# Two of eight experts for each token: from all experts for all tokens to tiles of chosen rows, planned on the chip

## The chip, the cores and the metric

One Trainium2 chip, eight NeuronCores, each with its own four of 32 sequences and no exchange between cores. The metric is the time on the device in microseconds of the slowest core. Engines are named as in the profile: PE is TensorE, DVE VectorE, ACT ScalarE, POOL GpSimd, SP SyncE.

## What is computed

Gated slot attention over x (32 sequences, 256 tokens, 128 wide), added to x and normalised; then a layer with causal softmax attention (16 heads of 8) and a mixture of experts; added and normalised again. All in float32. The part that the change touches:

```python
gate_logits = nx @ gate_W                                  # 8 experts
topk_vals, topk_idx = jax.lax.top_k(gate_logits, 2)
gate_w = jax.nn.softmax(topk_vals, axis=-1)
dense_gates = jnp.sum(one_hot(topk_idx, 8) * gate_w[..., None], axis=-2)
for e in range(8):
    h = gelu(einsum('bsd,fd->bsf', nx, fc1_w[e]) + fc1_b[e])      # 128 -> 512
    y = einsum('bsf,df->bsd', h, fc2_w[e]) + fc2_b[e]             # 512 -> 128
    moe_out = moe_out + y * dense_gates[..., e:e + 1]
```

Only two of the eight gates of a token are not zero.

## The kernel before

A core has four batches (sequences) of 256 tokens, as two token tiles of 128 (T = 2). The work of batch n has three parts: A (slot attention), B (softmax attention, and the router at its end) and M (experts). One list, SCHEDULE, gives the order of all steps of all parts. Each engine has its own function for a step and walks through the list in that order, so on each engine the steps stand in a fixed queue, and semaphores tie the engines together. A step such as `B2.s3` is batch 2, step s, unit 3. The steps `W0` are warm-up matmuls on a constant.

Steps that matter here: `x1c` and `nht` (statistics and transpose of the normalised input; the root of the variance is made on POOL), `pqk` (projections; SP then copies q and k, cut into three bfloat16 parts, to stacked partitions, twelve DMAs), `sc` (12 units of scores for the maxima), `mt`, `s` (12 units of scores, with an exp each on ACT), `av`, `tr`, `at`, `pr2`, `nh2` (attention's output, second normalisation, its transpose nx2T), `lg` (router logits, top 2 on DVE), `gate`, `gt` (softmax of two, gates as a 256x8 table, its transpose).

Experts before, batch m: 16 units `up` (m, u), each half an expert: two matmuls of 128x128 weights with the 256 columns of nx2T into one of two banks; DVE adds the bias into `hx`; `gelu` on ACT for a whole expert, 1024 columns; `b2` adds the gated second bias; 16 units `down`, each one expert and one token tile: four matmuls of 128 columns, and DVE multiplies by the gate's column and adds to `acc`. `end0` and `end1` normalise and SP stores. All weights (`fc1s`, `fc2s`, 2 MB each) are loaded once into SBUF. M0 stands in the list among A3 and B1, M1 among B2 and B3, the first ups and most downs of M2 among B3, and M3 stands alone at the end. A logical float32 matmul is two instructions of PE in the profile; nearly all matmuls are recorded at the helper's line L507.

## Time and profile before

| | us |
|---|---|
| three runs | 480.44, 484.31, 512.84; median 484.31 |
| the profiled execution: span of the slowest core (core 2) | 478.4 |
| spans of all eight cores | 465.0 to 478.4 |
| PE busy | 407.6 (85% of the span) |
| DVE, ACT, POOL busy | 269.6, 150.4, 87.2 |

The span runs from the first to the last instruction of a core. The median of the three runs is 5.9 us above it. The granted clock of PE, on average over the span, is 0.858 of full speed on this core and 0.858 to 0.892 on all.

### The profile page before, as it was taken

Reading aid. Unit: us, or ns where it says so; the run is one execution under the profiler, and the core shown is the slowest. Engines: PE = TensorE matmul, PEld = TensorE weight load, DVE = VectorE, ACT = ScalarE, POOL = GpSimd, SP = SyncE. Lnnn points to the kernel's source line nnn. Section 1 sums busy time; section 2 is a strip of 40 time slices with the busy share of each in tenths; the row PEclk is TensorE's granted clock in tenths of the full one; section 3 lists DMA queues with packets and bytes.
Section 4 is the critical chain, followed back from the end, with each engine's and each line's share of the span. In section 5 each row is a group of like instructions: output and inputs, shape, how many; then the busy total and the mean of one; then the engine's idle time right before and its main releaser. Section 6 shows DMA issues by size and latency. Waiting matters only on the chain.

```text
span 478.4 us, 6554 instructions; the slowest of 8 cores (465.0 to 478.4 us)
## 1 busy us (share of the span) xinstructions
PE 407.6 (85%) x2588; PEld 301.4 (63%) x2588; DVE 269.6 (56%) x717; ACT 150.4 (31%) x198; POOL 87.2 (18%) x125
## 2 busy tenths in 40 slices
PE   5869999878999995782999997649888999987995
PEld 5628787855977453371657677525655576787685
DVE  0357655366668124674466447736954277766853
ACT  1771201053110336131003671111370226912420
POOL 5661302281120213220010110700000000000000
PEclk9999975899799667686559999965995599999999
DMA  7000000003820000025000000250050000000000
GB/s 162 25 1 1 1 1 0 1 22 105 275 47 1 2 12 0 0 24 44 0 1 0 3 1 1 27 51 1 2 66 2 1 3 13 1 1 1 11 1 11
DMA packets 11098, 11.09 MB, mean 23 GB/s; under 512 B 892, under 2 KB 10300, under 8 KB 10812
## 3 DMA queue, kind: packets, MB, share of 16 engines
q1 hardware_dynamic: 11068, 10.68, 11.2%
q8 instruction: 20, 0.33, 0.3%
q14 instruction: 10, 0.08, 0.1%
HBM read 6.90 MB, written 0.52 MB: 16 GB/s over the span
## 4 chain that ended last, share of the span: by engine, by line
PE 70%; DVE 13%; DMA 6%; SPq 4%; issue 3%; ACT 2%; POOL 1%; POOLq 0%; DVEq 0%; ACTq 0%
PE ps L507 66%; DMA Qst_attn<-parts_attn 4%; DVE hx L1199 4%; SPq L477 2%; SPq L475 2%; DMA arena<-arena 1%; PE ps L632 1%; DVE arena L924 1%; DMA k_proj<-in_k_proj 1%; PE ps L584 1%; DVE arena L912 1%; DVE arena L934 1%; DVE nmax_attn L1108 1%; DMA Qst_attn<-mT_attn 1%; DVE nh_attn L891 1%
## 5 line engine op out<-in xcount | busy, mean ns | idle before, releaser
L507 PE MATMUL ps<-arena 128*128 128x128 f32 (+11 forms) x578 | 88.8, 322 | 9.7 <-DMA arena<-arena 3.1
L507 PEld LDWEIGHTS ps<-arena 128*128 128x128 f32 (+4 forms) x578 | 61.7, 182 | 23.7 <-issue 13.7
L1199 DVE TENSOR_SCALAR hx<-ps,fc1bs 128x256 f32<-128x256 f32 x128 | 55.0, 478 | 20.2 <-PE ps L507 20.0
L507 PE MATMUL ps<-fc2s,hx 128*128 128x128 f32 (+1 forms) x536 | 66.3, 280 | 0.0
L507 PEld LDWEIGHTS ps<-fc2s,hx 128*128 128x128 f32 (+1 forms) x536 | 63.6, 196 | 0.5 <-issue 0.2
L507 PE MATMUL ps<-nx2T_attn,fc1s 128*128 128x256 f32 x192 | 53.4, 423 | 0.3 <-DVE hx L1199 0.3
L1361 ACT ACTIVATE hx<-hx 128x1024 f32<-128x1024 f32 x32 | 32.8, 1052 | 37.2 <-DVE hx L1199 37.2
L507 PEld LDWEIGHTS ps<-nx2T_attn,fc1s 128*128 128x128 f32 x192 | 39.0, 215 | 6.8 <-issue 0.9
L1211 DVE SCALAR_TENSOR_TENSOR acc<-ps,gatesm,acc 128x128 f32<-128x128 f32 x64 | 21.9, 347 | 32.4 <-PE ps L507 32.1
L507 PE MATMUL ps<-k_masks 128*128 128x256 bf16 (+1 forms) x96 | 36.9, 384 | 0.0
L1108 DVE TENSOR_REDUCE nmax_attn<-ps 128x2 f32<-128x512 f32 (+1 forms) x36 | 23.5, 684 | 17.3 <-PE ps L507 17.1
L1328 ACT ACTIVATE pT_attn<-ps 128x512 f32<-128x512 f32 x36 | 21.1, 597 | 37.9 <-PE ps L507 37.7
L507 PEld LDWEIGHTS ps<-k_proj 128*128 128x128 f32 x200 | 26.3, 204 | 9.8 <-DMA k_proj<-in_k_proj 4.9
L507 PE MATMUL ps<-k_proj 128*128 128x128 f32 x200 | 27.8, 289 | 4.9 <-DMA k_proj<-in_k_proj 4.9
L507 PE MATMUL ps<-Kst_attn,Qst_attn 48*128 48x128 bf16 (+1 forms) x96 | 17.3, 294 | 16.3 <-DMA Qst_attn<-parts_attn 16.3
L507 PEld LDWEIGHTS ps<-Kst_attn,Qst_attn 48*128 48x128 bf16 x96 | 6.4, 107 | 28.5 <-DMA Qst_attn<-parts_attn 16.9
L507 PEld LDWEIGHTS ps<-k_masks 128*128 128x128 bf16 x96 | 9.6, 100 | 22.8 <-issue 21.2
L1466 POOL TENSOR_TENSOR rstd_attn<-mv_attn,eps 128x2 f32<-128x2 f32 x6 | 1.8, 297 | 106.4 <-DVE mv_attn L1055 106.4
L1290 ACT ACTIVATE arena<-arena 128x512 f32<-128x512 f32 x6 | 3.8, 630 | 48.5 <-DVE arena L986 48.4
L507 PE MATMUL ps<-arena,fc1s 128*128 128x256 f32 x64 | 16.0, 392 | 3.1 <-DVE hx L1199 1.3
L1446 POOL TENSOR_TENSOR arena<-arena 128x512 f32<-128x512 f32 x6 | 7.6, 1267 | 54.5 <-ACT arena L1290 54.5
L507 PE MATMUL ps<-Qst_attn,Kst_attn 51*128 51x256 bf16 (+1 forms) x96 | 17.1, 289 | 0.5 <-ACT pT_attn L1328 0.3
(312 smaller groups left out, 588.0 us busy)
## 6 DMA issues: line engine op xcount, KB each, us to landing
fc1s<-in_fc SPq DMA_DIRECT2D x1, 2048.0 KB, 7.4
fc2s<-in_fc SPq DMA_DIRECT2D x1, 2048.0 KB, 12.5
Qst_attn<-parts_attn SPq DMA_DIRECT2D x18, 64.0 KB
Kst_attn<-parts_attn SPq DMA_DIRECT2D x18, 64.0 KB
arena<-arena SPq DMA_DIRECT2D x12, 64.0 KB
out_dram<-xo SPq DMA_DIRECT2D x4, 128.0 KB, 1.8
k_gates<-in_k_gates SPq DMA_DIRECT2D x1, 453.0 KB, 5.9
arena<-in_x_T SPq DMA_DIRECT2D x3, 128.0 KB, 2.4
```

What stands on the lines that cost most here:

```text
L475: sp.dma_start(S.Qst[at], S.parts[:, part, 0, :]).then_inc(S.s_q_stack, 16)
L477: sp.dma_start(S.Kst[at], S.parts[:, part, 1, :]).then_inc(S.s_k_stack, 16)
L507: return nc.tensor.matmul(o, l, r, start=start, stop=stop, skip_group_check=onto)
L584: last = nc.tensor.transpose(tiles(L.bank[1 + t], hp), tiles(L.Y[:, t, :], hp), ident[:])
L632: last = nc.tensor.transpose(tiles(L.bank[t], hp), tiles(L.thf[:, t, :], hp), ident[:])
L891: last = V.tensor_scalar(o[:, t, :], x[:, t, :], stats[:, t, 0:1], root[:, t:t + 1], ALU.subtract, ALU.mult)
L1108: V.tensor_reduce(o, S.bank[u % 3].rearrange("p (h n) -> p h n", h=n), AX_X, ALU.max).then_inc(S.s_s_max, 1)
L1199: last = V.tensor_scalar(hx[:, e, f, :], bank[6 + (u + 1) % 2][:, k * N:(k + 1) * N], fc1bs[:, e * FC + f:e * FC + f + 1], None, ALU.add)
L1211: V.scalar_tensor_tensor(acc[:, t, :], bank[6 + (u + 1) % 2][:, 0:128], gatesm[:, t, e:e + 1], acc[:, t, :], ALU.mult, ALU.add).then_inc(s ...
L1328: X.activation(S.pT[:, g % 2, w, :], S.bank[u % 2], ACT.Exp).then_inc(S.s_p_ready, 1)
L1361: X.activation(hx[:, e].rearrange("p f n -> p (f n)"), hx[:, e].rearrange("p f n -> p (f n)"), ACT.Gelu)\
L1446: P.tensor_tensor(L.thf[:, t, :], L.okE[:, t, :], L.E[:, t, :], ALU.mult).then_inc(L.s_qe_ready, 1)
```

## The change

Batches are taken in two groups, (0, 1) and (2, 3). For each group the rows (token, choice) are sorted by expert, and each expert's rows fill whole tiles of 128. 512 tokens with two choices are 1024 rows or 8 tiles; with remainders of eight experts at most 15, and always 15 are computed (`NK`). New steps:

- `rk`: DVE marks the two choices; PE counts with triangular and all-ones bfloat16 matmuls of 8 columns how many rows of the expert come before each token; DVE makes the row number in the buffer `xg_dram` (512 rows for each expert).
- `scat`: POOL writes the normalised rows to that buffer in DRAM by four indirect DMAs.
- `plan`: DVE turns the counts into the expert, the source rows, the weight rows and the bias columns of the 15 tiles; `posn` makes the place of each result.
- `gx`: POOL gathers the rows of four tiles by an indirect DMA each; `xt`: PE reads four expert numbers into registers and transposes four tiles, ACT applies the norm's weight.
- `wc`: POOL fetches the tile's first weights, 256 KB from DRAM, by an indirect DMA into one of three buffers. They no longer stay in SBUF.
- `up`, `gelu`, `down`: four matmuls of 128 columns, bias on DVE, gelu of 512 columns on ACT, four matmuls with `fc2s` addressed by the register, copy by ACT, and SP stores the tile's 128x128 result to DRAM. One bank for each of up and down.
- `gy`, `comb`: POOL gathers two results for each token (four indirect DMAs a batch), DVE weights and adds them. Then `end0`, `end1` as before.

Other: `gd`, `onehot` and the like are kept for all batches, `acc` takes the place of `x1`, several semaphores are merged, an extra fill and a DMA blank `xg_dram` at the start. Group 0's tiles stand in the list among B2 and B3, group 1's alone at the end; `F0`, `F1` (gather, combine, end) stand between. Up to A3 and B0 the list is the same but for the new steps of B0. Indirect DMAs in all: 16 scatters, 30 gathers of rows, 30 of weights, 16 of results. The core of the diff (lines of the new code; the old `up` and `down` are shown above):

```diff
+GROUPS = ((0, 1), (2, 3))
+GB = len(GROUPS[0])
...
+NK = 2 * GT + NE - 1
+XC = 4
...
+WB = 3
...
+B1.lg B1.rk B1.scat A3.x1 B1.gate B1.gt B1.b2 G0.plan G0.gx0 G0.gx1 B2.x1c B2.nht B3.x1c B2.pqk B3.nht F0.posn B2.sc0
+F1.posn B2.sc1 G0.wc0 B2.sc2 G0.wc1 B2.sc3 B2.sc4 G0.xt0 B2.sc5 G0.gx2 B2.sc6 G0.gx3 B2.sc7 G0.up0 B2.sc8 G0.gelu0
+B2.sc9 G0.wc2 B2.sc10 G0.up1 B2.sc11 G0.gelu1 B2.mt B3.pqk G0.down0 B2.s0 G0.wc3 B2.s1 G0.up2 B2.s2 G0.gelu2 B2.s3
...
+G0.up11 B3.s7 G0.gelu11 B3.s8 G0.down10 B3.av1 G0.wc13 B3.s9 B3.s10 G0.up12 B3.av2 G0.gelu12 B3.s11 G0.down11 B3.av3
+G0.wc14 B2.gt G0.up13 B2.b2 G0.gelu13 B3.tr0 G0.down12 B3.tr1 G0.up14 B3.at B3.pr2 G0.gelu14 B3.nh2 G0.down13 B3.lg
+G0.down14 B3.rk B3.scat B3.gate B3.gt B3.b2 F0.gy F1.gy F0.comb F0.end0 F0.end1 F1.comb F1.end0 F1.end1 G1.plan G1.gx0
+G1.gx1 F2.posn F3.posn G1.wc0 G1.wc1 G1.xt0 G1.gx2 G1.gx3 G1.up0 G1.gelu0 G1.wc2 G1.up1 G1.gelu1 G1.down0 G1.wc3
+G1.up2 G1.gelu2 G1.down1 G1.xt1 G1.wc4 G1.up3 G1.gelu3 G1.down2 G1.wc5 G1.up4 G1.gelu4 G1.down3 G1.wc6 G1.up5 G1.gelu5
...
+                n = tile_no(g, k)
+                sp.wait_ge(s_y_out, n + 1)
+                sp.dma_start(y_dram[g][k * 128:(k + 1) * 128, :], ysb[:, n % YS, :]).then_inc(s_y_stored[n % YS], 16)
...
+            sp.dma_start(xg_dram[:, :].rearrange("(p r) d -> p r d", p=128), blank[:].unsqueeze(1).broadcast_to([128, NE * CAP // 128, D]))\
+                .then_inc(s_blanked, 16)
...
+            def rk(b):
+                S = attn[b]
+                g, q = group[b], place[b]
+                pe.wait_ge(s_mask_ready, nth(b))
+                for t in range(T):
+                    i = q * T + t
+                    for j in range(i + 1):
+                        last = mm(S.bank[1][:, t * NE:(t + 1) * NE], onesb if j < i else triub, gmask[:, g, j, :], j == 0, j == i)
+                if q == GB - 1:
+                    for j in range(GT):
+                        last = mm(S.bank[1][:, T * NE:(T + 1) * NE], onesb, gmask[:, g, j, :], j == 0, j == GT - 1)
+                last.then_inc(s_rk_ps, 1)
+            chosen = {}
...
+            def xt(g, j):
+                pe.wait_ge(s_plan_ready, nth(g, 2, 1))
+                width = min(XC, NK - j * XC)
+                chosen[g, j] = nc.values_load_multi_w_load_instructions(
+                    eki[0:1, g, j * XC:j * XC + width], engines=[mybir.EngineType.PE], min_val=0, max_val=NE - 1)[1]
+                pe.wait_ge(s_xg_in[j], sum(16 * width for _ in range(g + 1)))
+                held = tile_no(g, max(j * XC - 2, 0))
+                if held:
+                    pe.wait_ge(s_y_out, held)
+                for k in range(j * XC, j * XC + width):
+                    last = nc.tensor.transpose(tiles(bank[7], k - j * XC), xg[:, k, :], ident[:])
+                last.then_inc(s_xgt_ps, 1)
+            def up(g, k):
+                n = tile_no(g, k)
+                pe.wait_ge(s_xgt_ready, nth(g, NXC, k // XC + 1))
+                pe.wait_ge(s_w_in[n % WB], nth(n // WB, 16, 16))
+                if n:
+                    pe.wait_ge(s_h_raw, n)
+                for f in range(FC):
+                    last = mm(bank[6][:, f * 128:(f + 1) * 128], wbuf[:, n % WB, f * 128:(f + 1) * 128], xgT[:, k, :])
                 last.then_inc(s_f1_ps, 1)
+            def down(g, k):
+                n = tile_no(g, k)
+                pe.wait_ge(s_h_ready, n + 1)
+                if k % XC == XC - 2 and k + 2 < NK:
+                    pe.wait_ge(s_xgt_ready, nth(g, NXC, k // XC + 2))
+                if n:
+                    pe.wait_ge(s_y_out, n)
...
+                dve.wait_ge(s_rk_ps, nth(b))
+                ranks = S.bank[1][:, 0:T * NE].rearrange("p (t e) -> p t e", t=T)
...
+                                    steps[:].unsqueeze(1).broadcast_to([128, NE, GT]), ALU.is_gt)
+                own(V.tensor_tensor(S.rko[:], onehot[:, b], S.rke[:].unsqueeze(1).broadcast_to([128, 2, T, NE]), ALU.mult))
+                with nc.allow_low_precision(reason="whole numbers under 2**24"):
+                    V.tensor_reduce(dest[:, b, :], S.rko[:].rearrange("p j t e -> p (j t) e"), AX_X, ALU.add).then_inc(s_dest_ready, 1)
...
+            def plan(g):
+                if first(g):
+                    dve.wait_ge(s_expert_consts_in, 16 * N_EXPERT_CONSTS)
+                dve.wait_ge(s_dest_ready, nth(GROUPS[g][-1]))
+                over_k = [128, NK, NE]
+                own(V.tensor_reduce(ntile[:], over[:], AX_X, ALU.add))
+                own(V.tensor_tensor_scan(tend[:], ones, ntile[:], 0.0, ALU.mult, ALU.add))
+                V.tensor_tensor(kexp[:], tend[:].unsqueeze(1).broadcast_to(over_k), kcol.unsqueeze(2).broadcast_to(over_k), ALU.is_le)
+                own(V.tensor_tensor(ntile[:], tend[:], ntile[:], ALU.subtract))
+                own(V.tensor_reduce(ekf[:], kexp[:], AX_X, ALU.add))
+                own(V.tensor_scalar(base[:, g], ntile[:], 128.0, None, ALU.mult))
+                own(V.tensor_scalar(ekf[:], ekf[:], NE - 1.0, None, ALU.min))
+                V.tensor_tensor(off[:], ecap, base[:, g], ALU.subtract)
+                V.tensor_copy(eki[:, g, 0:NK], ekf[:])
+                V.tensor_scalar(wrow[:, g], ekf[:], 128.0, krow[:, 0:1], ALU.mult, ALU.add)
+                own(V.tensor_tensor(kexp[:], iota[:].unsqueeze(1).broadcast_to(over_k), ekf[:].unsqueeze(2).broadcast_to(over_k),
+                                    ALU.is_equal))
+                own(V.tensor_tensor(koff[:], kexp[:], off[:].unsqueeze(1).broadcast_to(over_k), ALU.mult))
+                own(V.tensor_reduce(srcf[:], koff[:], AX_X, ALU.add))
+                own(V.tensor_tensor(srcf[:], srcf[:], klast, ALU.min))
+                V.tensor_tensor(srcu[:, g], srcf[:], krow, ALU.add).then_inc(s_plan_ready, 1)
+                own(V.tensor_tensor(kbias[:].rearrange("p (k f) e -> p k f e", k=NK),
+                                    fc1bs[:].rearrange("p (e f) -> p f e", e=NE).unsqueeze(1).broadcast_to([128, NK, FC, NE]),
+                                    kexp[:].unsqueeze(2).broadcast_to([128, NK, FC, NE]), ALU.mult))
+                V.tensor_reduce(bsel[:, g], kbias[:], AX_X, ALU.add).then_inc(s_plan_ready, 1)
...
+            def comb(b):
+                dve.wait_ge(s_acc_ready, nth(b))
+                for t in range(T):
+                    dve.wait_ge(s_yg_in[b % 2][t], nth(b // 2, 32, 32))
+                    V.scalar_tensor_tensor(acc[:, b, t, :], ygb[:, b % 2, t, 0, :], gd[:, b, t, 0:1], acc[:, b, t, :], ALU.mult, ALU.add)\
+                        .then_inc(s_comb, 1)
+                for t in range(T):
+                    dve.wait_ge(s_comb, nth(b, 2 * T, t + 1))
+                    V.scalar_tensor_tensor(acc[:, b, t, :], ygb[:, b % 2, t, 1, :], gd[:, b, t, 3:4], acc[:, b, t, :], ALU.mult, ALU.add)\
+                        .then_inc(s_comb, 1)
...
+            def xt(g, j):
+                act.wait_ge(s_xgt_ps, nth(g, NXC, j + 1))
+                k = j * XC
+                width = min(XC, NK - k)
+                if not first(g):
+                    act.wait_ge(s_f1_ps, tile_no(g - 1, k + width - 1) + 1)
+                X.activation(xgT[:, k:k + width, :].rearrange("p k n -> p (k n)"), bank[7][:, 0:width * 128], ACT.Identity,
+                             bias=ln2c[:, 1:2], scale=ln2c[:, 0:1]).then_inc(s_xgt_ready, 1)
...
+            def down(g, k):
+                n = tile_no(g, k)
+                act.wait_ge(s_y_ps, n + 1)
+                if n >= YS:
+                    act.wait_ge(s_y_stored[n % YS], stored(n % YS, n))
+                X.activation(ysb[:, n % YS, :], bank[7][:, 0:128], ACT.Copy).then_inc(s_y_out, 1)
...
+            def scat(b):
+                S = attn[b]
...
+                        pool.wait_ge(s_xg_in[j], 16 * min(XC, NK - j * XC) * group[b])
+                for j in range(2):
+                    for t in range(T):
+                        at = j * T + t
+                        P.indirect_dma_start(xg_dram[:, :], bass.IndirectOffsetOnAxis(dest[:, b, at:at + 1], 0),
+                                             S.nh[:, t, :], None).then_inc(s_scattered[place[b]], 16)
+            def gx(g, j):
+                if j == 0:
+                    for q in range(GB):
+                        pool.wait_ge(s_scattered[q], nth(g, 32 * T, 32 * T))
+                    pool.wait_ge(s_plan_ready, nth(g, 2, 1))
+                if not first(g):
+                    pool.wait_ge(s_xgt_ps, nth(g - 1, NXC, j + 1))
+                for k in range(j * XC, min((j + 1) * XC, NK)):
+                    P.indirect_dma_start(xg[:, k, :], None, xg_dram[:, :], bass.IndirectOffsetOnAxis(srcu[:, g, k:k + 1], 0))\
+                        .then_inc(s_xg_in[j], 16)
+            def wc(g, k):
+                n = tile_no(g, k)
+                if k == 0:
+                    pool.wait_ge(s_plan_ready, nth(g))
+                if n >= WB:
+                    pool.wait_ge(s_f1_ps, n - WB + 1)
+                P.indirect_dma_start(wbuf[:, n % WB, :], None, fc1[:, :], bass.IndirectOffsetOnAxis(wrow[:, g, k:k + 1], 0))\
+                    .then_inc(s_w_in[n % WB], 16)
+            def gy(b):
+                pool.wait_ge(s_posn_ready, nth(b))
+                if b == GROUPS[group[b]][0]:
+                    for i in range(YS):
+                        pool.wait_ge(s_y_stored[i], stored(i, tile_no(group[b] + 1, 0)))
+                if b >= 2:
+                    pool.wait_ge(s_comb, nth(b - 2, 2 * T, 2 * T))
+                for t in range(T):
+                    for j in range(2):
+                        at = j * T + t
+                        P.indirect_dma_start(ygb[:, b % 2, t, j, :], None, y_dram[group[b]][:, :],
+                                             bass.IndirectOffsetOnAxis(posn[:, b, at:at + 1], 0)).then_inc(s_yg_in[b % 2][t], 16)
             def end(m):
```

## Rows read from the trace of the kernel before

**Rows 1.** The page's head, busy shares, and granted clock in 40 slices.
```profile
span 478.4 us, 6554 instructions; the slowest of 8 cores (465.0 to 478.4 us)
...
PE 407.6 (85%) x2588; PEld 301.4 (63%) x2588; DVE 269.6 (56%) x717; ACT 150.4 (31%) x198; POOL 87.2 (18%) x125
...
PEclk9999975899799667686559999965995599999999
```

**Rows 2.** Windows: length, busy (x) of PE, PEld, DVE, ACT, POOL; clock, DMA, GB/s.
```profile
226.60:291.00 64.40, 61.30 (x399) 42.97 (x400) 35.36 (x88) 21.36 (x30) 7.43 (x8) 0.81 0.00 1
291.00:320.70 29.70, 17.26 (x119) 15.49 (x118) 18.23 (x71) 5.52 (x7) 8.89 (x11) 0.86 0.29 32
320.70:431.50 110.80, 104.13 (x682) 71.49 (x683) 68.04 (x193) 43.64 (x58) 2.67 (x6) 0.85 0.07 10
431.50:439.00 7.50, 6.48 (x59) 6.29 (x57) 4.97 (x27) 3.15 (x4) 0.00 (x0) 1.00 0.01 2
439.00:459.00 20.00, 16.85 (x73) 12.10 (x74) 15.71 (x42) 8.31 (x8) 0.89 (x2) 1.00 0.02 7
459.00:474.00 15.00, 14.19 (x128) 14.00 (x126) 6.44 (x20) 0.16 (x1) 0.00 (x0) 1.00 0.01 1
```

**Rows 3.** The same windows, tile nx2T_attn alone (ups): PE, PEld, ACT.
```profile
226.60:291.00 64.40, 13.48 (x44) 9.44 (x44) 0.00 (x0) 0.81 0.00 1
320.70:431.50 110.80, 31.34 (x120) 23.17 (x120) 0.56 (x1) 0.85 0.07 10
```

**Rows 4.** The same windows, tile hx alone (downs on PE, bias on DVE, gelu).
```profile
226.60:291.00 64.40, 5.20 (x41) 4.97 (x42) 9.49 (x22) 6.00 (x6) 0.00 (x0) 0.81 0.00 1
320.70:431.50 110.80, 28.01 (x204) 26.96 (x205) 24.88 (x58) 15.16 (x15) 0.00 (x0) 0.85 0.07 10
```

**Rows 5.** Windows as rows 2 of two stretches, then the first for tile fc1s.
```profile
220.00:240.00 20.00, 13.36 (x53) 8.69 (x53) 6.70 (x11) 0.93 (x2) 1.26 (x1) 0.50 0.17 14
360.20:387.00 26.80, 26.75 (x167) 15.94 (x168) 11.69 (x28) 3.58 (x6) 0.00 (x0) 0.62 0.01 2
...
220.00:240.00 20.00, 1.92 (x4) 1.20 (x4) 0.00 (x0) 0.00 (x0) 0.00 (x0) 0.50 0.17 14
```

**Rows 6.** Groups by line and form: busy us, mean ns | idle before, releaser.
```profile
L1361 ACT ACT_TABLE_LOAD x9 | 11.5, 1283 | 0.2
...
L1290 ACT ACTIVATE arena<-arena 128x512 f32<-128x512 f32 x6 | 3.8, 630 | 48.5 <-DVE arena L986 48.4
...
L924 DVE TENSOR_TENSOR arena<-ps,k_gates 128x512 f32<-128x512 f32 x12 | 8.3, 689 | 11.1 <-PE ps L507 11.0
...
L1169 DVE TENSOR_SCALAR gates_attn<-k_attn,topf_attn,gd_attn 128x8 f32<-128x8 f32 x6 | 1.7, 288 | 0.1
...
L1466 POOL TENSOR_TENSOR rstd_attn<-mv_attn,eps 128x2 f32<-128x2 f32 x6 | 1.8, 297 | 106.4 <-DVE mv_attn L1055 106.4
...
L1446 POOL TENSOR_TENSOR arena<-arena 128x512 f32<-128x512 f32 x6 | 7.6, 1267 | 54.5 <-ACT arena L1290 54.5
...
L1453 POOL TENSOR_TENSOR arena<-arena,neghalf 128x16 f32<-128x16 f32 x3 | 8.7, 2913 | 0.2
```

**Rows 7.** Chain that ended last (start, us, what), second stage and end.
```profile
305.34 0.64 SPq L475
306.02 0.61 SPq L477
...
312.59 8.12 DMA Qst_attn<-parts_attn
...
473.62 0.50 DVE bnm L1220 x2
...
475.88 0.26 DVEq L124
```

**Rows 8.** DMA issues: tiles, queue, count, KB each, us to landing.
```profile
arena<-in_x_T SPq DMA_DIRECT2D x3, 128.0 KB, 2.4
out_dram<-xo SPq DMA_DIRECT2D x4, 128.0 KB, 1.8
```

More of the change, by code:

```diff
@@ L33 @@
 U32 = mybir.dt.uint32
+I32 = mybir.dt.int32
 ALU = mybir.AluOpType
@@ new lines, in posn_ @@
+            def posn_(b):
+                dve.wait_ge(s_plan_ready, nth(group[b], 2, 2))
+                own(V.tensor_tensor(fpe[:], rank[:, b], base[:, group[b]].unsqueeze(1).broadcast_to([128, T, NE]), ALU.add))
+                own(V.tensor_tensor(fpo[:], onehot[:, b], fpe[:].unsqueeze(1).broadcast_to([128, 2, T, NE]), ALU.mult))
+                with nc.allow_low_precision(reason="whole numbers under 2**24"):
+                    V.tensor_reduce(posn[:, b, :], fpo[:].rearrange("p j t e -> p (j t) e"), AX_X, ALU.add).then_inc(s_posn_ready, 1)
```

422 lines of the change are left out of this document (227 added, 195 removed).

## Prediction

> **What bounds the kernel now.** I read the head of the page first [rows 1]. TensorE is busy for 407.6 of 478.4 us, nobody else for more than 56%, so each removed matmul counts wherever TensorE is what ends the waits. The granted clock differs from slice to slice, between full speed and half, and a busy share therefore says little of the work done. The second view is the table by stage [rows 2]. I cut it at the points where the order of work changes hands: from the first attention scores of batch 1 (226.6) to its gate logits (291.0), from there to the first scores of batch 2 (320.7), from there to the gate logits of batch 3 (431.5), and the tail. TensorE is busy for 61.3 of 64.4 us in the first, for 17.3 of 29.7 in the second, for 104.1 of 110.8 in the third. The second stage is a chain of latencies: in the chain of waits SyncE issues twelve stacking DMAs at about 0.65 us each and the last one lands 8.1 us later [rows 7]. The same table for the tiles of the experts' layers [rows 3, 4] gives what of each stage is expert work. After the logits of batch 3 there are 46.9 us: the last downs of batch 2 to 439, the ups of batch 3 to 459 (TensorE 16.9 of 20), its downs to 474 (14.2 of 15), then statistics and the store. That tail is short because the gates are not needed to begin: the ups run at once, the gates are made beside them. So: two dense stages, in which less matmul work shows, one latency stage, and a tail.
>
> **What the change does to the amount of matmul.** Before, each batch costs 32 ups of 256 columns and 64 downs of 128, which is 65,536 columns for four batches. After, each pair of batches has 15 tiles (8 full ones for 512 tokens times two choices, and up to 7 for the remainders of eight experts; always 15, whatever the router says), each with 4 ups and 4 downs of 128 columns: 30,720 columns. 47% is left. A logical f32 matmul is two instructions, and the downs at full clock take 14.19 us for 128 of them [rows 2], 0.111 us each, so a tile of 16 instructions is 1.77 us, all 30 tiles 53 us.
>
> **Stage by stage, from the profiled execution (478.4 us).**
>
> *To 226.6.* New here is batch 0's ranking: about ten small DVE instructions (0.29 us is the dearest kind, [rows 6]) and four scatters on POOL, behind which batch 3's last masking of q waits. Removed are two ups' bias adds. The blanking of the 2 MB buffer lies on SyncE's queue behind the constants; what hides it is that its first reader is batch 0's scatter near 195, and the next loads are wanted near 100. I take +2, between 0 and +6.
>
> *226.6 to 291.* Expert work on TensorE is 13.48 us of ups and 5.20 of downs [rows 3, 4], 18.7 in a stage where TensorE has 3.1 us of idle. Left are score units, softmax units and batch 3's recurrence, light matmuls. In the latency stretch 220 to 240 the clock was at half (0.50, TensorE busy 13.4 of 20), and from 360.2 to 387 at 0.62 although TensorE was busy for 26.75 of 26.8 us [rows 5], so the light work will lose a part of the full-speed stretches it had beside the experts. I give back 4 us: -15, between -20 and -8.
>
> *291 to 320.7.* The hand-over to batches 2 and 3 gets longer. The chain after: logits 0.5, DVE's top-2 1.2 and three one-hot steps 0.7, 11 small rank matmuls 1.3, five DVE steps 1.3: 5.0. Then DVE has x1 of batch 3, gates, their transpose and the bias of the second layer (4.5), and then the plan, which stands ahead of batch 2's statistics in the order: 13 small steps at about 0.25 to the first signal, 3.3, so 12.8. POOL then gathers eight tiles of rows (gx0, gx1) before it reaches the root of batch 2's variance. What does an indirect DMA cost POOL? No row of the trace has one. Below it lies POOL's smallest instruction, 0.30 us, and above it the dearest, 2.91; SyncE's issue of a plain DMA is 0.61 to 0.65 [rows 6, 7]. POOL must read 128 row numbers and make 128 descriptors in software, which is nearer to a two-input instruction over 128 partitions (1.27) than to an issue in hardware. I take c = 1.3. So 8 c = 10.4 makes 23.2; root, centring, transposes, projection and cast 5.8, twelve issues 7.9, landing 8.1: 45.0 where there were 29.7. +15, which is 4.9 + 8 c.
>
> *320.7 to 431.5.* Without the experts TensorE has 104.1 - 31.3 - 28.0 = 44.8 us [rows 2 to 4]. In come 15 tiles, 26.6, and the transposes of the gathered rows with the loads of expert numbers into TensorE's registers, which I put at 3.4. That is 74.8. Then ScalarE: gelu and exp have different tables, a load takes 1.28 us [rows 6], and the new order switches between them 22 times in this stage (counted in the order), where before it was 9. The score units wait for the exp two units before, so I let half of the 22 loads show: 14. With the 6.7 us that TensorE idles now, 95: -16. If nothing shows, it is 76 (-35); if the tiles run at half clock, 0.48 us per up instruction of 256 columns [rows 5], so 0.24 for 128 and 3.8 us a tile instead of 1.77, it is 125 (+14).
>
> *The tail, 46.9 us now.* After the logits of batch 3 nothing is left to stand beside the experts of the second group, and every step waits for the one before: 5.2 to the row numbers; 4 scatters and then the 8 gathers of the first group's results, which stand ahead on POOL, 12 c = 15.6; landing 2.2 (128 KB landed in 1.8 and 2.4 us, [rows 8]); combining, statistics, root, centring, twice and partly beside POOL, with a wait for the first output's store (the same steps take 2.6 us at the end now, [rows 7]): 5; the plan, which stands behind them on DVE, 3.3: 31.3. Then 8 gathers of rows, 2 of weights, 7 of rows, and the third of weights, 18 c = 23.4, and its landing, 2.5: tile 2 starts at 57.2 (tiles 0 and 1 run meanwhile). Tiles 2 to 14: a tile is up 0.9, bias add from PSUM 0.69, gelu 0.63 [rows 6], then down 0.9 once the copy of the previous result has freed the one bank: 2.4 us each with one tile overlapping the next, 31; the three later transposes share that bank, 2 us each, 6; last copy and store 3: 97.2. Then 8 gathers of results 10.4, landing 2.2, combining 1.4, ending 2.6, store 2.2: 116. That is +69, and 38 c of it is POOL: 20 + 38 c.
>
> Sum: +2 - 15 + 15 - 16 + 69 = +55, a span of 533. The median of the runs shown, 484.3, is 5.9 above the span; I add it: **539 us**. Where the gain goes: the expert matmuls shrink by half, most of that was in stages that allow it, and the tail takes the double of it back.
>
> **Two rules of the Trainium skill.** The rows show the clock at half in a stretch of waiting [rows 5]. "TensorE: Matmul & The Clock Gate", section "Part 1: The HAM clock gate", says that the half clock is the default and that only sustained activity lifts it. By it the tail's tiles, with waits between them, would stay at 1.2 GHz; by my sum they run at 2.4. It is the third rival. The second: "SBUF — State Buffer", section "SBUF: two separate sides", says that a DMA issued by GpSimd can starve because its descriptors can't be written while VectorE holds the port that the two share. No row here shows an indirect DMA; by this rule those in the third stage, beside a DVE that is busy for 68 of 110.8 us, cost more than those in the tail. It speaks for the second rival.
>
> **Rivals.** The sum depends on c as 46 c (8 in the hand-over, 38 in the tail).
>
> 1. *As above*, c near 1.3: 539, itself from 512 to 565. Chance 0.57.
> 2. *POOL is the bound.* c at 2.1, half way from 1.3 to POOL's dearest row: +37; waits of POOL reach weight loads in the third stage too: 580. For it: one queue carries scatters, gathers, weights and the variance roots in order, and 92 indirect DMAs are issued. Against it: POOL is nearly idle from 320 on now. Chance 0.15.
> 3. *The tail's tiles run at half clock*: 3.8 + 0.6 of wait instead of 2.4 for 13 tiles, +26, and a part of the same in the third stage, +10: 575. For it: [rows 5]; against it: 439 to 459, busy 16.9 of 20 with waits for DVE, was at full clock. Chance 0.12.
> 4. *The other side: POOL hands an indirect DMA off like a small instruction*, c = 0.3 [rows 6]: -46, and the dense stages gain their full amount (-20 and -35): 539 - 46 - 5 - 19 = 469. It decides from c about 0.4 down (2% faster is 474.6), and only with both dense stages at their best. For it: the landing may overlap across DMAs. Chance 0.08.
> 5. *Even*: c like SyncE's 0.65 and the dense stages at their best: 539 - 30 - 24 = 485. Chance 0.08.
>
> That the change does not do what it says can be left out: the count of 15 tiles is fixed in the order, and the number of matmuls with it.
>
> **How the numbers follow.** The likeliest is 539. The range from 500 to 592 leaves out the fourth and fifth cases (0.16) and a little above the second. Faster by over 2% is rival 4, 0.08; within 2% (a measurement of this kernel can tell no less than that from no change, its three runs lie between 480 and 513) rival 5, 0.08; slower 0.84.
>
> **What would show it.** In the profile after: the logits of batch 3 stand about 14 us earlier than now (near 417), and over 110 us remain behind them. POOL's queue in the tail is issuing indirect DMAs nearly without a gap, at c each, up to the third weight load, and the first up of the second group stands 40 to 50 us behind the logits. The tile pitch in the tail is 2.1 to 2.8 us; 4 or more means half clock or late weights (the wait named tells which: a DMA into the weight buffer, or none). TensorE's wait for the gathered rows and ScalarE's table loads (about 22 more) are to be seen in the third stage. I am wrong in the mechanism if the tail is under 80 us, if c is under 0.7, or if the third stage is longer than before.

## The result: 574.4 us, 18% slower

The changed kernel takes 574.41 us (median of 5 runs, 565.38 to 575.69), the kernel before 484.31 in the runs beside it; the ratio is 1.181 (95% interval 1.169 to 1.193). Ratios go by the undisturbed executions of both kernels alone, so they are not the ratio of the two medians. Measured again later, beside the last experiments: 574.0 us, 1.202 (1.185 to 1.220). Predicted were 539 us, in a range from 500 to 592. Direction and range hold; the point is 35 us too low, and where those lie is the subject of what follows.

The head of the page after, to be read against [rows 1]:

```profile
span 563.0 us, 6402 instructions; the slowest of 8 cores (546.3 to 563.0 us)
...
PE 379.3 (67%) x2358; PEld 275.9 (49%) x2358; DVE 232.7 (41%) x635; ACT 156.9 (28%) x240; POOL 176.8 (31%) x218
...
PEclk9999857998978677556565555789977755569965
```

Less than half of the expert columns are left, and TensorE is busy for 28 us less out of 408. The line of the granted clock says why: 11 of the 40 slices stood at 5 or 6 before, 17 do now. The stages, cut at the same events as [rows 2] (windows: length, busy (x) of PE, PEld, DVE, ACT, POOL; clock, DMA share, GB/s); the last row is the third one for the tiles' own instructions:

```profile
226.50:289.50 63.00, 57.19 (x311) 34.61 (x311) 24.26 (x59) 12.42 (x22) 7.53 (x8) 0.58 0.00 1
289.50:335.70 46.20, 7.50 (x33) 5.21 (x33) 16.72 (x74) 1.33 (x3) 28.99 (x31) 0.50 0.31 60
335.70:446.10 110.40, 89.84 (x612) 62.17 (x612) 44.73 (x123) 61.48 (x90) 17.30 (x20) 0.79 0.20 48
446.10:466.00 19.90, 4.39 (x26) 3.45 (x26) 6.96 (x40) 1.62 (x3) 12.55 (x14) 0.50 0.16 46
466.00:501.20 35.20, 6.75 (x28) 5.93 (x28) 8.38 (x36) 2.69 (x3) 18.93 (x21) 0.55 0.22 65
501.20:537.50 36.30, 31.33 (x227) 28.91 (x227) 9.68 (x14) 13.84 (x32) 10.40 (x11) 0.91 0.39 106
537.50:563.00 25.50, 0.00 (x0) 0.00 (x0) 5.17 (x22) 0.12 (x1) 9.36 (x12) 0.52 0.12 34
...
335.70:446.10 110.40, 41.86 (x247) 38.85 (x247) 10.35 (x15) 15.97 (x33) 11.47 (x12) 0.79 0.20 48
```

| stage | before | predicted | after |
|---|---|---|---|
| to the first scores of batch 1 | 226.6 | 228.6 | 226.5 |
| first dense stage, to the logits of batch 1 | 64.4 | 49.4 | 63.0 |
| hand-over, to the first scores of batch 2 | 29.7 | 45 | 46.2 |
| second dense stage, to the logits of batch 3 | 110.8 | 95 | 110.4 |
| tail | 46.9 | 116 | 116.9 |
| span | 478.4 | 533 | 563.0 |

The two latency stages came out as worked out. The two dense stages, which should have given 31 us, gave 1.8. Those 29 us are the whole miss of the span; the rest of the 35 is that the median of the runs stands 11.4 us above the profiled span, where I took over the 5.9 of before. The profiled execution itself took 565.4, 2.4 above its span: most of the 11.4 is that the median execution was a slower one.

What an indirect DMA costs GpSimd (groups by line: count, busy us, mean ns, idle before) is to be seen now, and below it the eight gathers that stand ahead of the root of batch 2's variance (start, duration; idle in brackets; of the eight the first and the last):

```profile
L1655 POOL DMA_INDIRECT room<-in_fc,wrow x30 | 28.6, 952 | 72.8 <-PE ps L553 64.3 <-remote 5.7 <-issue 2.8
L1645 POOL DMA_INDIRECT room<-xg_dram,srcu x30 | 28.5, 949 | 16.1 <-issue 12.5 <-DVE srcu L1287 3.6
L1669 POOL DMA_INDIRECT room<-yg,posn x16 | 15.2, 951 | 14.6 <-DMA yg<-room 10.5 <-issue 4.0
```

```profile
302.17 0.98 POOL L1645 DMA_INDIRECT room<-xg_dram,srcu  x1 [3.64 <-DVE srcu L1287]
...
310.72 0.94 POOL L1645 DMA_INDIRECT room<-xg_dram,srcu  x1 [0.27 <-issue]
311.68 0.21 POOL L1607 TENSOR_TENSOR rstd_attn<-mv_attn,eps 128x2 f32<-128x2 f32 x1
```

0.95 us and 0.27 to the next: c = 1.22 us, where I took 1.3.

### The profile page after: what moved, and what is told of

The parts are those of the page before. It is cut to its first block, busy times and chain, and to the rows that moved or that the text cites. A ratio compares the mean times of both kernels' runs of the same rounds, so it can differ in the third digit from the quotient of the medians.

```text
span 563.0 us, 6402 instructions; the slowest of 8 cores (546.3 to 563.0 us)
## 1 busy us (share of the span) xinstructions
PE 379.3 (67%) x2358; PEld 275.9 (49%) x2358; DVE 232.7 (41%) x635; ACT 156.9 (28%) x240; POOL 176.8 (31%) x218
## 4 chain that ended last, share of the span: by engine, by line
PE 59%; issue 12%; DVE 9%; ACT 6%; DMA 5%; SPq 3%; DVEq 2%; another core or an unknown queue 2%; POOL 1%; POOLq 0%; ACTq 0%
PE ps L553 54%; DMA Qst_attn<-parts_attn 3%; DVEq L1320 2%; SPq L514 1%; ACT L1452 1%; SPq L512 1%; PE ps L902 1%; PE ps L678 1%; ACT L1495 1%; DMA k_proj<-in_k_proj 1%; DVE arena L995 1%; DMA out_dram<-xo 1%; ACT pT_attn L1452 1%; DVE arena L983 1%
## 5 line engine op out<-in xcount | busy, mean ns | idle before, releaser
L553 PE MATMUL ps<-room 128*128 128x128 f32 (+1 forms) x320 | 56.1, 336 | 15.7 <-DVE room L1321 7.6
L553 PEld LDWEIGHTS ps<-room 128*128 128x128 f32 x320 | 51.9, 247 | 19.6 <-issue 16.7
L1321 DVE TENSOR_TENSOR room<-ps,bsel 128x512 f32<-128x512 f32 x30 | 20.7, 691 | 80.2 <-PE ps L553 48.0
L1655 POOL DMA_INDIRECT room<-in_fc,wrow x30 | 28.6, 952 | 72.8 <-PE ps L553 64.3
L553 PE MATMUL ps<-fc2s,room 128*128 (+2 forms) x296 | 43.3, 297 | 1.2 <-ACT room L1503 0.8
L553 PEld LDWEIGHTS ps<-fc2s,room 128*128 128x128 f32 (+1 forms) x296 | 39.9, 211 | 2.5 <-issue 2.1
L1645 POOL DMA_INDIRECT room<-xg_dram,srcu x30 | 28.5, 949 | 16.1 <-issue 12.5
L902 PE MATMUL ps<-k_gates,room 128*128 128x128 f32 x30 | 6.4, 347 | 36.5 <-DMA room<-xg_dram,srcu 27.8
L1495 ACT ACTIVATE room<-room 128x512 f32<-128x512 f32 x30 | 18.9, 630 | 41.4 <-DVE room L1321 31.7
L902 PEld LDWEIGHTS ps<-k_gates,room 128*128 128x128 f32 x30 | 4.3, 178 | 38.2 <-DMA room<-xg_dram,srcu 28.1
L1487 ACT ACTIVATE room<-ps,k_attn 128x512 f32<-128x512 f32 (+1 forms) x8 | 6.0, 751 | 60.4 <-issue 33.5
## 6 DMA issues: line engine op xcount, KB each, us to landing
xg_dram<-blank SPq DMA_DIRECT2D x1, 2048.0 KB, 11.9
```

The lines of the kernel that those rows point to most:

```text
L553: return nc.tensor.matmul(o, l, r, start=start, stop=stop, skip_group_check=onto)
L902: last = nc.tensor.transpose(tiles(bank[7], k - j * XC), xg[:, k, :], ident[:])
L1321: V.tensor_tensor(hb[:, n % 2], bank[6].rearrange("p (f n) -> p f n", f=FC), bsel[:, g, k * FC:(k + 1) * FC].unsqueeze(2).broadcast_to([12 ...
L1487: X.activation(xgT[:, k:k + width, :].rearrange("p k n -> p (k n)"), bank[7][:, 0:width * 128], ACT.Identity, bias=ln2c[:, 1:2], scale=ln2 ...
L1495: X.activation(h, h, ACT.Gelu).then_inc(s_h_ready, 1)
L1645: P.indirect_dma_start(xg[:, k, :], None, xg_dram[:, :], bass.IndirectOffsetOnAxis(srcu[:, g, k:k + 1], 0))\
```

## The experiments

Two theories for the dense stages. **A:** the expert matmuls of before had kept TensorE's granted clock up; without them the light attention work, which is bound by TensorE, runs at half clock and gives the gain back. **B:** chains between the engines set the pace of these stages at any clock. For the rest: does the latency go by the number of indirect DMAs on GpSimd's queue?

The table has the medians over the eight cores of each profiled execution, cut on every core at the same events (columns: the stages as above; the tail in three: to the first turned rows of the second group, tiles, what is behind the last matmul), and the median time of the runs.

| run | 1st dense | hand-over | 2nd dense | to rows | tiles | end | time |
|---|---|---|---|---|---|---|---|
| before | 65.2 | 30.1 | 111.4 | | | | 484.3 |
| after | 62.2 | 46.5 | 109.4 | 35.8 | 52.4 | 26.9 | 574.4 |
| c_after | 61.5 | 46.5 | 107.8 | 35.8 | 52.8 | 27.0 | 574.0 |
| e1_fill | 60.6 | 46.1 | 106.7 | 35.8 | 52.7 | 27.0 | 573.3 |
| e2_waits | 61.2 | 47.6 | 109.3 | 35.8 | 53.3 | 26.9 | 575.8 |
| e7_bridge | 52.8 | 53.6 | 109.0 | 38.1 | 51.2 | 27.1 | 586.0 |
| e6_before_thin | 72.3 | 38.8 | 106.0 | | | | 501.3 |
| e5_exp | 62.2 | 46.8 | 103.7 | 35.8 | 53.2 | 26.8 | 567.4 |
| e11_late | 61.4 | 46.6 | 90.6 | 17.1 | 111.9 | 26.9 | 588.5 |
| e4_double | 62.9 | 55.7 | 112.0 | 40.3 | 66.1 | 25.0 | 610.4 |
| e3_order | 62.9 | 46.9 | 108.3 | 18.3 | 66.7 | 27.0 | 572.4 |
| e8_handover | 62.3 | 38.1 | 112.1 | 35.7 | 52.4 | 26.8 | 566.2 |
| e9_tail | 62.2 | 46.5 | 109.3 | 18.5 | 53.1 | 34.8 | 572.1 |
| e10_all | 53.0 | 46.7 | 105.8 | 18.4 | 52.8 | 34.7 | 566.7 |

(The kernel before took 478.2 us beside e1 to e4, 480.5 beside e5 and e7 to e9, 480.2 beside the other four.)

**The same again.** 

> The changed kernel itself once more, as the measure for the others on one chip, since a ratio to the kernel before moved by 1 to 2% from chip to chip. All theories: ratio 1.17 to 1.20; dense stretches 62 and 109 us, hand-over 46.5, tail 115 us (36 + 52 + 27), medians over the cores.

Its stages show what a difference of 1 or 2 us in this table is worth: nothing. The ratio, 1.202, lies a little above the forecast, so that a few microseconds of total time say nothing either, and the stages have to decide.

### The clock in the first dense stage

**Filler where the experts stood.**

```diff
-B1.sc3 B1.sc4 A3.ok1 ...
+B1.sc3 B1.sc4 W0.w100 W0.w101 W0.w102 W0.w103 A3.ok1 ...      (68 in the stage, in 15 places)
```

> The changed kernel with 68 extra TensorE units (one 128x128x128 float32 matmul each, into a bank that nothing reads) between the first scores of batch 1 and its logits, where the expert matmuls of batch 0 had stood; nothing else is changed. Theory A (TensorE's clock): without the expert matmuls the stretch ran at a granted clock of 0.58 instead of 0.81, and the light work, bound by TensorE, gave back at half speed what the removed work had cost. The filler then lifts the clock above 0.70, and pays for itself: the stretch stays at 61 to 66 us (63.0 in the changed kernel), the total within 4 us. Theory B (chains between the engines set the pace of the stretch, at any clock, with TensorE's busy time only stretched): the filler's 68 x 0.21 us come on top of a chain that does not get shorter, the stretch takes 70 to 77 us, the total rises by 8 to 14 us.

The stage took 60.6 us, not longer by 14 but as long as before (62.2, and 61.5 in the control), with 136 more TensorE instructions in it. That is theory A's forecast; B's, 70 to 77, is out. **Filling the waits.**

```diff
+W0.w (20 times)  ahead of B1.sc0        +X0.w (60 times)  ahead of G1.xt0
+W0.w (36 times)  ahead of B2.sc0        +X0.w (8 times)   ahead of G1.up0
```

> The changed kernel with 124 extra TensorE units (one 128x128x128 float32 matmul each, into a bank that nothing reads at the time) put where TensorE only waits: 20 before the first scores of batch 1, 36 before those of batch 2, 60 before the first turned rows of the second group and 8 before its first up. They lie within idle time, so that they add nothing by themselves. Theory A (clock): they lift the granted clock of what follows (0.50 at the start of each dense stretch), and the two dense stretches, 63.0 and 110.4 us, and the first tail tiles come out shorter, together by 10 to 20 us. Theory B (chains set the pace): the clock in the rows rises, the time stays within 3 us.

The median hardly moved (61.2, and the second dense stage 109.3), where A had 10 to 20 us for the dense stages and the first tiles together: a miss. But one core of the eight behaved otherwise. Windows of the first dense stage: e1_fill core 5; then e2_waits, core 0 (near the others) and core 2:

```profile
227.70:288.20 60.50, 57.22 (x447) 43.21 (x448) 24.24 (x59) 12.18 (x22) 7.54 (x8) 0.89 0.00 1
```

```profile
227.20:289.50 62.30, 56.49 (x310) 34.22 (x310) 24.24 (x59) 12.41 (x22) 7.52 (x8) 0.59 0.01 1
...
222.90:273.90 51.00, 42.12 (x308) 25.44 (x311) 23.80 (x59) 12.30 (x22) 7.54 (x8) 0.80 0.01 2
```

The same 311 weight loads and matmuls take 51.0 us at a granted clock of 0.80 and 62.3 at 0.59. On core 2 the clock was still at 1.00 when the first scores began and for 20 us behind; on core 0 it had fallen to 0.50 within 5 us of theirs. What stands ahead differs: the last filler reaches to the scores on core 2, and leaves TensorE mostly idle ahead of them on core 0 (windows of core 2, then of core 0):

```profile
217.00:223.00 6.00, 4.80 (x35) 4.62 (x34) 0.00 (x0) 0.00 (x0) 0.00 (x0) 0.80 0.45 41
228.00:243.00 15.00, 13.51 (x99) 9.56 (x98) 13.87 (x30) 2.34 (x4) 2.54 (x2) 1.00 0.00 1
```

```profile
222.00:227.20 5.20, 1.51 (x15) 1.32 (x14) 0.00 (x0) 0.00 (x0) 0.00 (x0) 1.00 0.41 29
232.00:237.00 5.00, 5.00 (x17) 2.23 (x17) 1.74 (x3) 0.00 (x0) 0.00 (x0) 0.50 0.01 3
```

So the next run has enough filler to reach them without a gap. **Bridging the waits.**

```diff
-W0.w (20)  -W0.w (36)  -X0.w (60)  -X0.w (8)
+W0.w (56)  +W0.w (72)  +X0.w (110) +X0.w (24)
```

> The changed kernel with 262 extra TensorE units (one 128x128x128 float32 matmul each, into a bank that nothing reads at the time), enough to fill nearly the whole of each wait and to reach the work behind it without a gap: 56 before the first scores of batch 1, 72 before those of batch 2, 110 before the first turned rows of the second group and 24 before its first up. In the earlier run with 124 of them most cores still fell to a granted clock of 0.59 before the dense stretch behind batch 1's scores began and took 60 to 62 us for it, while the one core that kept 0.80 took 51.0 us. Theory A (clock): now most cores do that stretch in 51 to 55 us, the next dense stretch falls by 3 to 6 us, and the first tiles of the tail run at full clock (-3 us); the total falls by 12 to 20 us. Theory B (the one fast core was fast for another reason): the clock rises, the stretches stay within 2 us of 62.2 and 109.4.

```profile
233.80:286.80 53.00, 46.12 (x312) 27.51 (x310) 23.99 (x59) 12.34 (x22) 7.53 (x8) 0.72 0.00 1
```

All eight cores now take 50.9 to 53.1 us for the first dense stage (the row is core 5's): **A is shown for this stage**: the work is the same, and with the clock at 0.72 instead of 0.59 it takes 9.4 us less in the median (62.2 to 52.8), most of the 12.8 us that were missing against my 49.4. The second dense stage did not move (109.0, where A had 3 to 6 us less), and the total rose by 12 us where A had it fall by 12 to 20, since the filler spilled over the waits: the first scores of batch 1 came 8.5 us late, those of batch 2 another 7.

**The kernel before, without expert columns.**

```diff
-last = mm(bank[6 + (u + 1) % 2][:, k * N:(k + 1) * N], fc1s[:, e, f * 128:(f + 1) * 128], S.nx2T)
+w = 8 if m == 0 else N
+last = mm(bank[6 + (u + 1) % 2][:, k * N:k * N + w], fc1s[:, e, f * 128:(f + 1) * 128], S.nx2T[:, 0:w])
```

and the same for the downs; the warm-up matmuls, which do not lie in this stage, also write to other places of the two expert banks. 

> The kernel before with every expert matmul of batch 0 cut to 8 columns (it leaves out nearly all of the expert products of batch 0, whose results are then wrong), all instructions of the other engines in place. It removes TensorE's work from the stretch first scores of batch 1 to logits of batch 1, and nothing else. Theory A (clock): the granted clock of the stretch falls from 0.81-0.90 to 0.5-0.7, and the stretch gives back most of the gain: 55 to 64 us instead of 65.2. Theory B' (the clock does not depend on the removed columns): the clock stays above 0.8 and the stretch falls to 45 to 52 us.

```profile
220.20:292.50 72.30, 70.27 (x406) 49.71 (x407) 35.17 (x88) 22.88 (x32) 7.44 (x8) 0.59 0.00 1
```

The clock fell to 0.59 as A says (0.81 to 0.90 before), but the size is a miss of both theories: with most expert columns gone the stage is 7 us *longer* than before. The expert instructions of this core (core 5), 92 in the stage, still show 16.0 us, 0.17 each; before, 85 of them with all their columns showed 18.7, or 0.22 each, at 0.81. In this stage cutting the columns saves little, and the clock that goes with them costs more.

### The second dense stage

**No table loads.**

```diff
-X.activation(h, h, ACT.Gelu)
+X.activation(h, h, ACT.Exp)
```

> The changed kernel with Exp in place of the gelu of the chosen experts (it leaves the gelu out, and computes exp in its place). ScalarE's attention work between the tiles is Exp and Copy, so the table no longer has to be switched twice for each tile. Theory G (table loads of 1.28 us stand on the chain of the third stretch, from the first scores of batch 2 to the logits of batch 3): the stretch goes from 109 us (median of the cores) to 90 to 98, the total falls by 12 to 20 us. Theory H (the loads lie beside TensorE's work; the stretch is paced by TensorE at its granted clock and by the waits at its head): the stretch falls by at most 5 us.

ScalarE's busy time in the stage falls from 61 to 34 us, the stage from 109.4 (107.8 in the run beside these) to 103.7: between the two theories, nearer to H. I had put 14 us for half of the 22 loads; about 5 us show. **Tiles out of the stage.**

```diff
-... G0.up0 B2.sc8 G0.gelu0 B2.sc9 ... G0.down13 B3.lg G0.down14 B3.rk ...
+... B2.sc8 B2.sc9 ... B3.lg B3.rk B3.scat B3.gate B3.gt B3.b2 G0.up0 G0.gelu0 G0.up1 ... G0.down14
```

> The changed kernel with the 15 tiles of the first group taken out of the third stretch (first scores of batch 2 to logits of batch 3) and run behind it, ahead of the second group's plan. Theory J (the stretch is paced by batch 2's and 3's own chains and by a TensorE at half clock at its head; the tiles lie beside them): it stays at 95 to 105 us instead of 109, and the tail grows by 30 us or more. Theory K (the tiles' own work, 42 us of TensorE, 10 us of VectorE, and the table loads, sets the pace): it falls to 75 to 90 us.

```profile
335.30:425.90 90.60, 71.58 (x365) 31.77 (x365) 35.26 (x108) 20.14 (x36) 5.96 (x8) 0.52 0.08 13
```

On every core it is 90 to 91 us, between the ranges of J (95 to 105) and K (75 to 90). The attention of two batches, with the first transposes of gathered rows still beside it, is 71.6 us of TensorE at 0.52; it was worth 44.8 at 0.85 in the kernel before, and the ratio of the clocks makes 73 of that (an estimate: 44.8 x 0.85 / 0.52). The tiles add 18 us to the stage, and the clock is 0.79 with them.

### The latency stages

**Each gather of rows twice.**

```diff
 for k in range(j * XC, min((j + 1) * XC, NK)):
+    P.indirect_dma_start(blank[:, 8 * k:8 * k + 8], None, xg_dram.rearrange("r (a c) -> (r a) c", c=8), ...)
     P.indirect_dma_start(xg[:, k, :], None, xg_dram[:, :], ...)
```

> The changed kernel with each of its 30 gathers of rows preceded by one more indirect DMA of 128 rows of 32 bytes by the same indices, which nobody reads. It doubles the number of indirect DMAs in the two gathers of rows but hardly their bytes. Theory E (the hand-over and the tail pay per indirect DMA issued on GpSimd, 0.95 us busy and 0.27 us between two): 8 more ahead of the step of batch 2 that stands behind them and 15 more in the tail, 23 x 1.22 = +28 us (24 to 31 if some of it is hidden by landings). Theory F (the landing of the DMAs is what counts, and the issue lies beside it): at most +10 us.

The hand-over grew by 9.2 us for 8 of them. On cores 4 to 7, which show the fewest stalls of the kind told at the end, the median span is 583.5 against 557.5 in the control, +26.0 for 23, or 1.13 us each; over all eight cores it is 590.2 against 561.5, and the time rose by 36, beyond E's range of 24 to 31, as cores 0 to 3 lost more. F, at most 10, is out: the number of indirect DMAs on the queue is the price, at 1.13 to 1.15 us each, and the added ones move only 1/16 of the bytes. Why the other cores lost more is open. **Gathers behind the roots.**

```diff
-G0.plan G0.gx0 G0.gx1 B2.x1c B2.nht B3.x1c B2.pqk
+G0.plan B2.x1c B2.nht B3.x1c G0.gx0 G0.gx1 B2.pqk
```

> The changed kernel with the first 8 gathers of rows moved on GpSimd's list from before the roots of batches 2 and 3 to behind them. Theory E (each indirect DMA ahead of the root costs the hand-over its 1.22 us): logits of batch 1 to first scores of batch 2 go from 46.5 us to 36.7 (+-1), and the total falls by 8 to 11 us, as the turned rows have slack of several us behind the first scores. Theory I (something else is late next there, as the plan on VectorE ahead of batch 2's centring, or SyncE's stacking of queries and keys): at most 4 us of it is seen.

The hand-over fell by 8.4 us to 38.1, a little short of the forecast (36.7, +-1) and far beyond I's 4. The median span fell by 5.7, and by only 1.6 against the control, as the second dense stage grew on cores 0 to 3: to 116.1 us in the median, with 107.8 on the other four. **Order of the tail, first way.**

```diff
-B3.b2 F0.gy F1.gy F0.comb F0.end0 F0.end1 F1.comb F1.end0 F1.end1 G1.plan
+B3.b2 G1.plan      (F0.gy behind G1.wc5, F0.comb F0.end0 behind G1.up6, F0.end1 behind G1.up7; F1 behind wc10, up11, up12)
```

> The changed kernel with the gathers, sums and stores of batches 0 and 1 moved from before the plan of the second group to between its tiles, on GpSimd's, VectorE's and SyncE's lists alike. Theory C (the tail is one serial chain through the queues of GpSimd and VectorE): the plan starts right behind the scatters of batch 3 (454.5 instead of 470.4) and everything behind it comes 13 to 18 us earlier; the total falls by that, less what the moved gathers cost between the tiles, at most 4. Theory D (what ends last there is the landing of the scatters, or a store that the stretch waits for in any case): the total stays within 3 us.

The turned rows came 17.5 us sooner, and the tiles took 14.3 us more: with 572.4 us nothing is gained, where C had put 13 to 18 less at most 4. D had the total right and not the reason, as the head of the tail did get shorter. GpSimd's rows on core 5 (start, duration, idle before) show the first of two such places: the root of batch 0 waits for statistics that stand on VectorE behind the bias add of tile 6, and the weights of tile 8 stand behind that root.

```profile
488.98 0.95 POOL L1655 DMA_INDIRECT room<-in_fc,wrow  x1 [0.27 <-issue]
495.08 0.19 POOL L1675 TENSOR_TENSOR rstdm<-mvm,eps 128x2 f32<-128x2 f32 x1 [5.15 <-DVE mvm L1347]
495.35 0.71 POOL L1676 TENSOR_TENSOR rstdm<-rstdm,neghalf 128x2 f32<-128x2 f32 x1
496.25 1.00 POOL L1655 DMA_INDIRECT room<-in_fc,wrow  x1 [0.19 <-issue]
```

**Order of need.**

```diff
-G1.plan G1.gx0 G1.gx1 F2.posn F3.posn G1.wc0 G1.wc1 G1.xt0 G1.gx2 G1.gx3 G1.up0 G1.gelu0 G1.wc2
+G1.plan G1.gx0 G1.wc0 G1.wc1 G1.wc2 G1.gx1 F2.posn F3.posn G1.xt0 G1.up0 G1.gelu0
```

with gx2 behind wc3, gx3 behind wc7, and F0 and F1 behind the last weights. 

> The changed kernel with GpSimd's tail list put in order of need: the plan of the second group directly behind the scatters, four gathers of rows, three of weights, then the other rows between the weights of later tiles, and the gathers, sums and stores of batches 0 and 1 behind the last tile's weights. In the earlier order run the plan came 17.5 us sooner, but 14.3 us of it were lost again because the moved gathers and the roots stood between the weights, and a tile waited for them. Theory C' (GpSimd's queue sets the tail, item by item): logits of batch 3 to the first turned rows 18 us, the tiles in 42 to 50 us instead of 52, the part behind the last matmul 27 to 32 us; total -16 to -26 us. Theory D' (the tiles are bound by each tile's own chain of 2.0 us and by the landing of the weights, so that what is won at the head is lost again in any order): the total falls by less than 6 us.

On the cores of one die C' holds: 18.5 and 44.9 us, their spans fall to 543.5 in the median (562.3 in the first profile of the changed kernel, 557.5 in the control). On the other die the tiles take 63.9 us and the span stays. The time goes by the slowest core: 572.1 us, nothing gained, so that C' (-16 to -26) missed for the total.

**All three together**, with less filler.

```diff
 hand-over and tail order as in the two runs above
+W0.w (40) ahead of B1.sc0   +W0.w (50) ahead of B2.sc0   +X0.w (16) ahead of G1.xt0
```

> The changed kernel with three edits together: GpSimd's first 8 gathers of rows behind the roots of batches 2 and 3, GpSimd's tail list in order of need, and 106 extra TensorE units (40 before the first scores of batch 1, 50 before those of batch 2, 16 before the first turned rows of the second group), fewer than in the run in which they spilled over the waits. If the three mechanisms add up (clock in the first dense stretch -9, gathers ahead of the root -9, tail order -10 to -16 on the cores of the better die): the total falls by 20 to 32 us against the changed kernel, to 535 to 550 us. If what is won early is given back in the third stretch, as the earlier runs hint (it grew by 5 us when the hand-over got shorter): 12 to 20 us.

Again two dies: on one 53.0, 38.2, 103.9, 18.4, 43.6 and 36.0 us, spans of 512 to 525, so there the gains add up (-40 against the control's 557.5); on the other the hand-over is 55.8 and the tiles 63.8, spans of 550 to 566. 566.7 us in all, 7 below the control, where both forecasts of the total (20 to 32 less, or 12 to 20) had more. What happens there can be seen in the plain filler, matmuls that wait for nobody. TensorE from 299 us on, first on core 1, then on core 5 (start, duration, count; idle before):

```profile
301.53 7.73 PE L560 MATMUL ps<-k_proj 128*128 128x128 f32 x54
310.31 0.49 PE L560 MATMUL ps<-k_proj 128*128 128x128 f32 x3 [1.05 <-issue]
313.24 0.59 PE L560 MATMUL ps<-k_proj 128*128 128x128 f32 x2 [2.43 <-issue]
315.45 0.37 PE L560 MATMUL ps<-k_proj 128*128 128x128 f32 x1 [1.62 <-issue]
317.64 0.37 PE L560 MATMUL ps<-k_proj 128*128 128x128 f32 x1 [1.81 <-issue]
320.55 0.37 PE L560 MATMUL ps<-k_proj 128*128 128x128 f32 x1 [2.54 <-issue]
...
326.38 6.75 PE L560 MATMUL ps<-k_proj 128*128 128x128 f32 x34
333.06 0.39 PE L560 MATMUL ps<-Kst_attn,Qst_attn 48*128 48x128 bf16 x4
```

```profile
299.37 12.84 PE L560 MATMUL ps<-k_proj 128*128 128x128 f32 x100
312.32 0.39 PE L560 MATMUL ps<-Kst_attn,Qst_attn 48*128 48x128 bf16 x4
```

100 matmuls in 12.8 us on core 5; on core 1, from 310 to 326, one every 0.7 to 2.9 us. GpSimd issues 18 indirect DMAs without a gap from 299.8 to 321.5 on core 1, and a like stream on core 5 from 297.6 on. That the stream is what stalls TensorE on core 1 is therefore not shown.

## Why the prediction missed, by its own steps

**First dense stage, predicted -15, measured -1.4: the step that failed is "I give back 4 us".** The removal itself was right: 18.7 us of expert work were to leave TensorE with 42.6 us, and core 2 of e2_waits has 42.12 at a clock of 0.80. But the stretch ran at 0.58 and TensorE was busy for 57.2: the clock took back 14.6 us, not 4. I had the row (a clock of 0.50 in the latency stretch just ahead, [rows 5]) and used it only for the share of light work that had stood beside the experts. The whole stage begins at half clock, and attention alone doesn't lift it. The two bridged runs (e7_bridge, e10_all) show this by removing the cause: 52.8 and 53.0 us.

**Second dense stage, predicted -16, measured -0.4: the term that was mis-sized is TensorE's own time**, 74.8 us put, 89.8 measured; the idle time beside it came as put (20.2 and 20.6). Of the 15.0, the tiles are 11.9: they and their transposes show 41.9 us where I had 26.6 + 3.4. I priced an instruction at 0.111 us from 128 downs in a row at full clock; in this stage a tile's instructions show 0.169 in the mean. They run between other work at a clock of 0.79, which by itself would make 0.14 of 0.111 (an estimate, 0.111 / 0.79); no run held the clock up in this stage, so how the rest divides is open. The attention is the other 3.1. The table loads were put too high (14, about 5 by e5_exp), which something else in the idle time made up for; what, is open. My upper bound, tiles at half clock, was 125, and the value lay between.

**Hand-over, predicted 45.0, measured 46.2, by the steps given:** plan ahead of batch 2's statistics, eight gathers at c (1.22 for 1.3), twelve issues. The landing of the last took 9.6 instead of 8.1; it lies beside further gathers, but that these slow it is not shown. e4_double and e8_handover show the term 8 c by adding and by moving it.

**Tail, predicted 116, measured 116.9,** the sum better than its parts: tile 2 began at 55.9 (57.2), tiles 2 to 14 with the last copy 35.3 (40, the pitch is 2.0 and not 2.4), the end 25.6 (18.8). That tile 2 came so near is in part luck: ahead of it this core has a stall that the sum does not hold. In the end GpSimd's gathers begin 2.4 us behind the last copy, when the results are stored, and 5 us stand behind the landing of the last output (issued by 556.2, 1.9 to land, the span ends at 563.0), which no row explains (VectorE, then GpSimd, of core 7):

```profile
501.19 0.69 DVE L1321 TENSOR_TENSOR room<-ps,bsel 128x512 f32<-128x512 f32 x1 [10.54 <-remote]
540.01 0.94 POOL L1669 DMA_INDIRECT room<-yg,posn  x1 [10.52 <-DMA yg<-room]
```

Tile 2's weights were issued at 495.47. On core 0, which has no such stall, tile 2 begins 3.4 us behind that issue; by this, an estimate, about 3 of the 55.9 us are the stall.

**To 226.6:** +2 put, none measured.

**The number and the range.** The likeliest case (1) was to lie between 512 and 565, and 574 is above it, though c and the tail came as it says. The upper part of the range came from rivals 2 and 3, whose c of 2.1 and tail tiles at half clock did not come; that it holds the result is luck, as the clock's price fell in the first dense stage, where I had it at 4 us. Of the signs I named, c, the tail and its pitch (2.0, just under my 2.1) came near; the logits of batch 3 at 417 did not: they stood at 446.

**The rivals.** POOL as the bound (2): c is far from 2.1, but e9_tail shows that its queue sets the tail's head. "TensorE: Matmul & The Clock Gate", section "Part 1: The HAM clock gate", of the Trainium skill says that the slow clock is the default state and activity releases it. I gave that rule a rival for the tail, where the trace has it for the first tiles only (tile 2's up takes 2.05 us at 502.0, tile 4's 1.06 at 509.8); its price was in the dense stages, at 0.58 for 0.81. The other rule, "SBUF — State Buffer", section "SBUF: two separate sides", of the Trainium skill says that GpSimd can't write the descriptors while VectorE holds the shared port. The issue times here do not show it: an indirect DMA in the second dense stage, with VectorE busy for 44.7 of 110.4 us, takes 0.94 us (346.4, 350.7, 360.5) as in the tail. Whether VectorE held that port at those moments is not shown. Rivals 4 and 5 needed c under 0.7 and both dense stages at their best, and neither came.

**What stays open:** why the second dense stage grew on one die only when the hand-over got shorter, what in it replaces the table loads, and how much of it the clock costs.

## What to carry to other kernels

Before you take matmuls away from a stage, ask what clock is left for the work that stays, and price that work at the lower clock if the stretch before it is a wait that runs at half clock, as here. A cut in columns need not be a cut in TensorE time, as the thinned run shows. Count the indirect DMAs ahead of each step that a chain needs, at 1.2 us each, and set GpSimd's list in the order of need, with no root behind another engine's queue between weights.
